# Placing the edges' fields with 16-bit one-hots, the column innermost, eight columns at a time

**Trace summary.** One profiled execution on the slowest core, in us unless ns is written; L12 is line 12 of the kernel. 1 busy time (PEld: TensorE's weight loads), 2 busy tenths in 40 slices (PEclk: granted clock), 3 DMA queues, 4 the chain that ended last, 5 costly groups with the idle time before them and its releaser, 6 DMA issues.

```text
span 1831.7 us, 49184 instructions
## 1 busy us (share of the span) xinstructions
PE 1656.1 (90%) x11360; PEld 1333.9 (73%) x11360; DVE 1570.9 (86%) x7632; ACT 1226.7 (67%) x3705; POOL 1356.0 (74%) x1545
## 2 busy tenths in 40 slices
PE   2456999949999999999999995999999999999996
PEld 1333555538888888888888885888888888888884
DVE  9997999958777777777777775999999999999997
ACT  2443666615666666666666663888888888888887
POOL 8201999987777777777777755788888888888883
PEclk8556999969999999999999997999999999999998
DMA  1000000016788778878777854445454544444452
GB/s 43 0 0 1 0 0 0 0 46 152 189 186 189 177 191 183 190 181 190 183 192 180 188 150 115 124 122 139 123 137 125 133 127 132 130 129 133 127 133 69
DMA packets 366376, 220.27 MB, mean 120 GB/s; under 512 B 31902, under 2 KB 345801, under 8 KB 366342
## 3 DMA queue, kind: packets, MB, share of 16 engines
q1 hardware_dynamic: 340323, 193.73, 41.9%
q0 software_dynamic: 25088, 25.85, 5.9%
q10 hardware_dynamic: 931, 0.30, 0.1%
HBM read 168.26 MB, written 77.10 MB: 134 GB/s over the span
## 4 chain that ended last, share of the span: by engine, by line
PE 51%; DVE 17%; POOL 11%; issue 10%; ACT 8%; DVEq 1%; ACTq 1%; DMA 0%; POOLq 0%; SPq 0%
PE psum L1603 8%; ACT sort_area L1927 6%; POOL src_oh L641 6%; PE psum L1688 5%; PE psum L1617 4%; PE psum L1583 4%; PE psum L1576 4%; PE psum L1589 4%; PE psum L1592 4%; PE psum L1681 4%; PE psum L1674 4%; POOL dinv L647 3%; DVE nat_area L1253 3%; DVE sort_area L1264 3%; DVE place_oh L832 2%
## 5 line engine op out<-in xcount | busy, mean ns | idle before, releaser
L696 POOL DMA_INDIRECT gx<-h_scratch,gidx x392 | 435.4, 1111 | 119.6 <-issue 104.4
L696 POOL DMA_INDIRECT gx<-in_x,gidx x392 | 420.5, 1073 | 118.1 <-issue 92.1
L1916 ACT ACTIVATE sort_area<-psum,gates 128x128 f32<-128x128 f32 x1176 | 314.8, 400 | 3.2
L1253 DVE SCALAR_TENSOR_TENSOR nat_area<-psum,vec 128x128 f16<-128x128 f32 x1176 | 255.6, 287 | 0.9 <-PE psum L1688 0.7
L641 POOL TENSOR_SCALAR src_oh<-iota,sort_s 128x128 f16<-128x128 f32 x200 | 125.0, 631 | 113.7 <-ACT sort_s L1804 113.7
L1701 PE MATMUL psum<-sort_area,ident 128*128 128x512 f32 x392 | 186.5, 598 | 6.6 <-ACT sort_area L1916 6.6
L1603 PE MATMUL psum<-wz,xT 128*128 128x256 f32 x784 | 185.2, 378 | 0.0
L1603 PEld LDWEIGHTS psum<-wz,xT 128*128 128x128 f32 x784 | 148.3, 189 | 30.2
L1830 ACT ACTIVATE s1T<-psum 128x512 f32<-128x512 f32 x196 | 117.1, 598 | 70.8 <-PE psum L1592 52.7
L1674 PE MATMUL psum<-oh,gx 128*128 128x128 f32 x784 | 152.7, 277 | 3.9 <-DMA gx<-h_scratch,gidx 3.9
L1681 PE MATMUL psum<-own,h1g 128*128 128x128 f32 x784 | 152.7, 277 | 0.0
(11 more groups left out here) (370 smaller groups left out, 4576.5 us busy)
## 6 DMA issues: line engine op xcount, KB each, us to landing
h_scratch<-h2g SPq DMA_DIRECT2D x97, 258.0 KB
xg<-in_x SPq DMA_DIRECT2D x97, 256.0 KB
xT<-in_xT SPq DMA_DIRECT2D x97, 256.0 KB
h_scratch<-h1g SPq DMA_DIRECT2D x97, 256.0 KB
h1g<-h_scratch SPq DMA_DIRECT2D x97, 256.0 KB
out<-sort_area SPq DMA_DIRECT2D x97, 256.0 KB, 2.2
h2g<-h_scratch SPq DMA_DIRECT2D x49, 258.0 KB
locb<-rows_scratch SPq DMA_DIRECT2D x98, 128.0 KB
```

The costliest lines, as they stand in the source:

```text
L696: nc.gpsimd.indirect_dma_start(out=gx[:, s, t, 0:width], out_offset=None, in_=table, in_offset=bass.IndirectOffsetOnAxis(ap=gidx[:, s, t:t ...
L1253: last = v.scalar_tensor_tensor(dot_junk[:, k, t, :], bank(2 + 3 * s + k)[:, t * P:(t + 1) * P], 0.0, vec[:, k * D:(k + 1) * D], ALU.max, ...
L1916: last = a.activation(ay[:, k, t, :], bank(2 + 3 * s + k)[:, t * P:(t + 1) * P], ACT.Relu, scale=gates[:, k, t:t + 1])
```

**Starting point.**

- median of 3 runs: 1826.36 us (1825.12 to 1827.54)
- the profiled execution: its time, its span: 1833.45 us, 1831.7 us
- PE (TensorE) busy: 1656.1 us, 90%
- DVE (VectorE) busy: 1570.9 us, 86%
- ACT (ScalarE) busy: 1226.7 us, 67%
- POOL (GpSimd) busy: 1356.0 us, 74%
- one-hot compares, L832: 147, 95.0 us busy, first start 37.0 us, last 144.8 us
- place matmuls, L1407: 588, first start 38.9 us, last 145.7 us

**Task.**

```python
src = jnp.concatenate([_s, _d, _loop]); dst = jnp.concatenate([_d, _s, _loop])
_o = jnp.argsort(dst, stable=True); src = src[_o]; dst = dst[_o]
...
x = _layernorm(x + L0(x, edge_index, ...))     # h[src], |h[dst] - h[src]|, segment sums over dst
x = _layernorm(x + L1(x, edge_index, ...))     # degree-weighted sums, three gated branches
return x
```

**Change tried.** The ramp is kept in f16 and repeated CB times (`iota_c`, [P, P, CB]), and `keep` is written as f16 (`keep16`). A compare still covers four columns, but writes them with the column innermost, so that the one-hot of a column has its 128 elements four apart; TensorE takes it as weights in that form. ScalarE stages and copies eight columns (CP) at a time, and TensorE fills one bank with eight columns, waiting for a compare ahead of each four. NCP becomes 592, a multiple of eight; the loops lose their remainders.

```diff
--- before.py
+++ after.py
@@ -29,7 +29,8 @@
     NPAD = NT * P
     CB = 4
     NC = -(-E // P)
-    NCP = -(-NC // CB) * CB
+    CP = 2 * CB
+    NCP = -(-NC // CP) * CP
     NB = -(-NC // P)
     ND = -(-(E - N) // (2 * CB * P)) * 2 * CB
     NF = 10
@@ -134,8 +135,10 @@
         tb = sb("tb", [P, NCP])
         last, other, keep, rcol, rlow, first = [sort_area[:, 2560 + k * NCP:2560 + (k + 1) * NCP] for k in range(6)]
         chunk_v = sb("chunk_v", [P, NF, NCP], f16)
-        step_v = sb("step_v", [P, 2, CB, NF], f16)
-        place_oh = sb("place_oh", [P, 4, CB, P], f16)
+        step_v = sb("step_v", [P, 2, CP, NF], f16)
+        place_oh = sb("place_oh", [P, 4, P, CB], f16)
+        iota_c = sb("iota_c", [P, P, CB], f16)
+        keep16 = sb("keep16", [P, NCP], f16)
         fields = sb("fields", [P, NF, P], f16)
         fieldsT = sb("fieldsT", [P, NF, P], f16)
         fold = sb("fold", [P, 2, NT], f16)
@@ -764,6 +767,7 @@
             v.tensor_copy(iota[:], tmp_i[:, 0:P])
             v.tensor_copy(iota_t[:], tmp_i[:, 0:NT])
             L(v.tensor_copy(part[:], iota_i[:, 0:1]))
+            L(v.tensor_copy(iota_c[:], iota_t[:, 0:P].unsqueeze(2).broadcast_to([P, P, CB])))
             for b in range(2):
                 for h in range(2):
                     v.tensor_scalar(part_of[:, 2 * b + h:2 * b + h + 1], part[:], float(P * b - h), None, ALU.add)
@@ -786,7 +790,7 @@
             L(v.tensor_copy(ld[:], tmp_i[:]))
             L(v.tensor_tensor(keep[:], ld[:], rlow[:], ALU.subtract))
             L(v.tensor_tensor(keep[:], keep[:], last[:], ALU.mult))
-            v.tensor_tensor(keep[:], keep[:], rlow[:], ALU.add)
+            v.tensor_tensor(keep16[:], keep[:], rlow[:], ALU.add)
             L(v.tensor_scalar(tmp2_i[:], d_i[:], 10, None, ALU.arith_shift_right))
             L(v.tensor_scalar(tmp_i[:], s_i[:], 31, None, ALU.bitwise_and))
             L(v.scalar_tensor_tensor(tmp_i[:], tmp_i[:], 6, tmp2_i[:], ALU.logical_shift_left, ALU.bitwise_or))
@@ -826,15 +830,12 @@
 
 
             def place_step(i, s):
-                def wide(t):
-                    return t[:, bass.ds(i * CB, CB)].unsqueeze(2).broadcast_to([P, CB, P])
-                io = iota[:].unsqueeze(1).broadcast_to([P, CB, P])
-                v.tensor_tensor(place_oh[:, s], io, wide(keep), ALU.is_equal).then_inc(place, 1)
+                rows = keep16[:, bass.ds(i * CB, CB)].unsqueeze(1).broadcast_to([P, P, CB])
+                v.tensor_tensor(place_oh[:, s], iota_c[:], rows, ALU.is_equal).then_inc(place, 1)
 
             at = 0
             for b in range(NB):
-                steps = min(P, NCP - b * P) // CB
-                n4 = steps // 4
+                n4 = min(P, NCP - b * P) // CB // 4
                 if b == 0:
                     for s in range(4):
                         place_step(s, s)
@@ -842,10 +843,7 @@
                     for s in range(4):
                         dve.wait_ge(placed, 4 * i + (at + s - 3))
                         place_step(4 * i + (at + s), s)
-                for s in range(4 * n4, steps):
-                    dve.wait_ge(placed, at + s - 3)
-                    place_step(at + s, s % 4)
-                at += steps
+                at += 4 * n4
 
                 if b:
                     dve.wait_ge(folded, b)
@@ -1396,31 +1394,28 @@
             mm(bank(4)[:, 0:3 * D + 3], ones_row[0:1, :], vec_row[0:1, 0:3 * D + 3], start=True, stop=True).then_inc(wT_ps, 1)
 
 
-            def place_step(i, s4):
-                s = s4 % 2
-                pe.wait_ge(place, i + 1)
+            def place_step(i, s):
                 pe.wait_ge(p_staged, i + 1)
                 if not (isinstance(i, int) and i < 2):
                     pe.wait_ge(p_copied, i - 1)
-                o = bank(s)[:, 0:NF * CB].rearrange("p (f c) -> p f c", f=NF)
-                for c in range(CB):
-                    last = mm(o[:, :, c], place_oh[:, s4, c, :], step_v[:, s, c, :], start=True, stop=True)
-                last.then_inc(placed, 1)
+                o = bank(s)[:, 0:NF * CP].rearrange("p (f c) -> p f c", f=NF)
+                for h in range(2):
+                    pe.wait_ge(place, 2 * i + (h + 1))
+                    for c in range(CB):
+                        last = mm(o[:, :, h * CB + c], place_oh[:, 2 * s + h, :, c], step_v[:, s, h * CB + c, :], start=True, stop=True)
+                    last.then_inc(placed, 1)
 
             at = 0
             for b in range(NB):
                 n = min(P, NCP - b * P)
-                steps = n // CB
-                n4 = steps // 4
+                n2 = n // CP // 2
                 if b == 0:
-                    for s in range(4):
+                    for s in range(2):
                         place_step(s, s)
-                with pe.Fori(1 if b == 0 else 0, n4) as i:
-                    for s in range(4):
-                        place_step(4 * i + (at + s), s)
-                for s in range(4 * n4, steps):
-                    place_step(at + s, s % 4)
-                at += steps
+                with pe.Fori(1 if b == 0 else 0, n2) as i:
+                    for s in range(2):
+                        place_step(2 * i + (at + s), s)
+                at += 2 * n2
                 pe.wait_ge(p_copied, at)
                 if b:
                     pe.wait_ge(fieldT_sb, b)
@@ -1739,14 +1734,14 @@
             a = nc.scalar
 
             def place_stage(i, s):
-                a.copy(step_v[:, s], chunk_v[:, :, bass.ds(i * CB, CB)].rearrange("p f c -> p c f")).then_inc(p_staged, 1)
+                a.copy(step_v[:, s], chunk_v[:, :, bass.ds(i * CP, CP)].rearrange("p f c -> p c f")).then_inc(p_staged, 1)
 
             def place_copy(i, s, b):
-                act.wait_ge(placed, i + 1)
-                if NCP // CB > 2 and not (isinstance(i, int) and i + 2 >= NCP // CB):
+                act.wait_ge(placed, 2 * i + 2)
+                if not (isinstance(i, int) and i + 2 >= NCP // CP):
                     place_stage(i + 2, s)
-                a.copy(fields[:, :, bass.ds(i * CB - b * P, CB)],
-                       bank(s)[:, 0:NF * CB].rearrange("p (f c) -> p f c", f=NF)).then_inc(p_copied, 1)
+                a.copy(fields[:, :, bass.ds(i * CP - b * P, CP)],
+                       bank(s)[:, 0:NF * CP].rearrange("p (f c) -> p f c", f=NF)).then_inc(p_copied, 1)
 
             act.wait_ge(zeroed, 4)
             act.dma_start(s_i[:, 0:NC - 1], srcc_d[:, :]).then_inc(eload, 16)
@@ -1782,7 +1777,7 @@
             place_stage(1, 1)
             at = 0
             for b in range(NB):
-                steps = min(P, NCP - b * P) // CB
+                steps = min(P, NCP - b * P) // CP
                 n2 = steps // 2 - (b == NB - 1)
                 if b:
                     act.wait_ge(fieldT, b)
```

**Effect.** The kernel now needs 1.8% less time.

The changed kernel takes 1795.51 us (median of 4 runs, 1792.01 to 1798.63) where the kernel before takes 1826.18 us (1825.12 to 1827.54): a ratio of 0.9824, 95% interval 0.9802 to 0.9847. That is 28 to 36 us less, 30.7 by the medians, inside the range of 1783 to 1819 and 2.5 us from the 1793 that was predicted.

What follows compares the result with a forecast made beforehand. It took VectorE's compares in placing to bound the stage: 1826 us less 34 (26 behind the first block, 8 in it) plus 1 gives about 1793 us, 8 in 10 between 1783 and 1819.

Steps and rivals of the forecast that it cites:

- VectorE sets the pace and everything later waits: Placing stage, 37 to about 147 us: VectorE is busy 16.53 of 17 us, so what the stage loses leaves the end.
- 16-bit inputs halve the compare's time for elements, so that one starts every 0.32 to 0.36 us: VectorE's placing compare: half the present time for elements, an estimate from f16 compares against a scalar; interval was 0.60 us.
- the sum: Whole kernel: 1826 us, less 34 in placing (26 behind the first block, 8 in it), plus 1: about 1793 us.
- The first block, 24 us to 16: Placing's first block, 31 compares with GpSimd busy: 24 us taken to become 16, 8 less.
- 0.5 us more ahead of placing: Ahead of placing: the f16 ramp and the four more columns cost about 0.5 us.
- TensorE and ScalarE do not limit: Placing, per eight columns: ScalarE some 0.5 us in 0.7, TensorE two groups of four at 0.28 us each; neither limits.
- Strided weights, the weak point: TensorE's loads of weights four elements apart: if striding doubles 0.05 us to 0.10 each, the kernel ends near 1818 us.
- the strongest way to slower: TensorE's strided loads at 0.2 us each put it in VectorE's place, about 1870 us; chance of slower overall 0.07.
- 26 us for the compares behind the first block: Placing behind the first block: 115 compares at 0.59 us become 116 at 0.36, 68 to 42 us.

**Why the prediction was right.**

The main cause of the measured 30.7 us is VectorE's compare. The placing stage ran at its pace, and it fell from 687 to 416 ns, one every 0.336 us instead of 0.60. But the whole of it becomes time only where ScalarE and TensorE keep up: with the new compare alone the kernel took 1816.91 us where the one before took 1829.08 in the same comparison, 12 us less, and with the wide steps alone 1833.33 us, no gain. Steps of eight columns are one way to keep up; four columns with four steps in flight and a longer loop in TensorE's queue came near, at a ratio of 0.9839 where the change has 0.9824.

The third column of the table is the time from the first compare of placing to the first ramp compare of the sort.

| what was built | median of one compare, ns | first compare to sort, us | ratio to before |
|---|---|---|---|
| before | 687 | 128.2 | 1 |
| wide steps alone | 681 | 128.9 | 1.0015 |
| wide steps, f16, column outside | 681 | 128.2 | 1.0005 |
| wide steps, f32, column inside | 681 | 128.5 | 1.0030 |
| new compare alone | 424 | 112.1 | 0.9927 |
| new compare, four steps ahead | 420 | 99.9 | 0.9863 |
| the same, TensorE's loop twice as long | 417 | 96.1 | 0.9839 |
| the change: new compare and wide steps | 416 | 92.7 | 0.9824 |

Point by point:

- *VectorE sets the pace and everything later waits.* Held. With the compare at 681 ns no other edit moved the stage; and the 33.6 us by which the sort starts sooner were still there at the end as 30.7 (28 to 36) between the medians. The profiled pair alone would have said 41.5: its two sorts differ by 4.1 us and its layers by 3.8, for reasons that no run shows.
- *16-bit inputs halve the compare's time for elements, so that one starts every 0.32 to 0.36 us.* Held at 0.336 us; the sum used 0.36. The half was a guess, and only half of the reason was given: it came from f16 compares against a scalar. f16 with the row number repeated along the innermost axis stayed at 681 ns, f32 with the column inside at 681 ns; only 16-bit operands that also lie side by side along the innermost axis made 416. The Trainium skill states this rule (VectorE: DVE Perf Modes, "What auto-detection actually checks"): two results a cycle if every tensor is 16-bit with step 1 or -1. The two compares that stayed at 681 ns and the one at 416 agree with it.
- *The first block, 24 us to 16.* Held: 32 compares took 25.06 us (36.98 to 62.04) and take 15.57.
- *0.5 us more ahead of placing.* Too low: the first compare starts 1.9 us later. The ramp takes 0.48, a wait for TensorE 0.69, and the last operations ahead of placing ran longer with GpSimd at work beside them (1.72 us for the last where it was 1.23). That GpSimd lengthened them is not shown. Not all of it is the ramp's: the three kernels with the same ramp and four columns a step started placing only 0.3 to 1.0 us later.
- *TensorE and ScalarE do not limit.* True of the built kernel, but this step had little margin and was argued from busy time alone. TensorE's pass of sixteen columns takes 1.34 us beside VectorE (0.87 us of loads, and a gap of 0.47 with a branch of 0.215 us in it), as long as four compares. At the start of a block, with the one-hots ready, its first pass took 1.21 us (60.06 to 61.27):

```profile
60.06 0.72 PE L1405 MATMUL psum<-step_v,place_oh 128*128 128x10 f16 x16
61.27 1.07 PE L1405 MATMUL psum<-step_v,place_oh 128*128 128x10 f16 x16 [0.49 <-ACT fields L1743]
```

With steps of four columns, whose busy times are 0.28 us on TensorE and 0.26 and 0.18 on ScalarE, each less than a compare's interval, the stage ran at 0.485 us: two groups in flight did not cover the way from TensorE to ScalarE and back. Four in flight gave 0.413 us, and a TensorE loop with half the branches 0.378. The wide steps put sixteen columns in flight instead of eight and need half as many waits for ScalarE; how much each of the two brings was not measured.
- *Strided weights, the weak point.* They cost little, and nothing of it shows in the time. At the start of a block, with one-hots ready, fifteen loads that followed each other took, with the wide steps alone and the 128 weights of a column side by side:

```profile
68.41 0.52 PEld L1402 LDWEIGHTS psum<-step_v,place_oh 128*128 128x128 f16 x15 [0.18 <-issue]
```

and after the change, with the weights four elements apart:

```profile
60.06 0.62 PEld L1405 LDWEIGHTS psum<-step_v,place_oh 128*128 128x128 f16 x15 [0.18 <-issue]
```

A single load takes 104 and 118 ns (medians), so one starts 0.030 us after the other in the first case ((0.52 - 0.10) / 14) and 0.036 in the second. The weak point feared 0.10 us for each load, and the strongest way to slower 0.2. The kernel with strided weights and a slow compare placed in 128.5 us, the one with contiguous weights in 128.9. The Trainium skill (TensorE: Matmul & The Clock Gate, "Weight-path perf modes — Fast Weight Load (FWL) and DoubleRow") gives the read pattern of the fast weight load as packed or strided. These loads fit it, but no run shows that they are of that kind.

The sum had 34 us less in placing and 1 more ahead; measured were 35.5 and 1.9. Part of this agreement is luck. The prediction's 26 us for the compares behind the first block came from intervals of 0.59 and 0.36 us; the measured 0.60 and 0.336 us, put into the same sum, make 30. Yet the stretch behind the first block shrank by 26.0 us, from 103.1 to 77.1, because the prediction left out a wait at the start of each later block. There VectorE may write four groups of one-hots ahead, and the fifth compare waits until TensorE has folded the block before and used the first group. The second block before:

```profile
64.94 2.49 DVE L832 TENSOR_TENSOR place_oh<-iota,sort_area 128x512 f16<-128x512 f32 x4
67.90 16.95 DVE L832 TENSOR_TENSOR place_oh<-iota,sort_area 128x512 f16<-128x512 f32 x28 [0.47 <-PE psum L1407]
```

and after:

```profile
57.57 1.42 DVE L834 TENSOR_TENSOR place_oh<-iota_c,keep 128x512 f16<-128x512 f16 x4
60.54 9.48 DVE L834 TENSOR_TENSOR place_oh<-iota_c,keep 128x512 f16<-128x512 f16 x28 [1.55 <-PE psum L1405]
```

From the first compare to the fifth it is 2.96 us before and 2.97 after: there the faster compare gains nothing. Over the four later blocks these waits grew from 1.9 to 6.2 us, which is the 4 us that the two sums differ by.

**What to carry to other kernels.**

Here a two-input VectorE compare with a broadcast ran faster in 16 bits only when the broadcast was not on the innermost axis (416 against 681 ns). So lay out the result with the varying operand innermost, even if TensorE then reads its weights strided (here 6 ns more for each). Before counting on a faster producer, check the round trip of its consumers with the buffers they have, and their queues' waits and branches, not their busy time. Look also for places where the producer waits for its consumer anyway, as at the start of each block here: a faster producer gains nothing there. Wider steps that gain nothing alone may be what lets another change pay.

**What the runs showed of the hardware that was not expected.**

Beside the shorter compare GpSimd's instructions were shorter too. During the first block GpSimd's masked copies beside the old compare took (count, busy us, mean ns, 36 to 60 us):

```profile
L623 POOL TENSOR_SCALAR bias_p<-s1T,bias_mask 32x256 bf16<-32x256 bf16 x4 | 7.7, 1921 | 0.3
```

and beside the new one (36 to 56 us):

```profile
L626 POOL TENSOR_SCALAR bias_p<-s1T,bias_mask 32x256 bf16<-32x256 bf16 x4 | 5.8, 1457 | 0.3
```

With f16 inputs but a slow compare the median of these copies stayed at 1922 ns, so in these runs it goes with the compare's length, not with its bytes. The Trainium skill (SBUF — State Buffer, "SBUF: two separate sides") has VectorE operations with two SBUF inputs and GpSimd operations that read SBUF exclude each other for a whole instruction. These rows fit it and do not prove it.

With the new compare and four steps in flight, the branch at the end of a pass of TensorE's loop took 0.21 us, where VectorE's took 0.056 and ScalarE's 0.045 beside it. And the sort has two paces, 223 to 224 and 227 us, for no cause that was found.
